# Graph layers: the node half of layer 2 before or after the edge sums

### Which function is being tuned?

```python
# N = 50000 nodes and 50000 edges, 128 features, 50 edge features; dst is sorted
h = relu(layernorm(x))
x = x + gcn(h, src, dst, edge_weight)          # layer 1, weights by node degree
h = relu(layernorm(x))
filt = silu(edge_attr @ We1 + be1) @ We2 + be2
agg  = segment_sum(h[src] * filt, dst)         # layer 2, edge half
node = silu(agg @ Wn1 + bn1) @ Wn2 + bn2       # layer 2, node half
return x + h + node
```

### What does the change do?

In layer 2 the matmul that sums equal keys now writes its result transposed (`fold`), ScalarE copies it, and TensorE multiplies it by the first node weights (`project`), so that `m_table` collects agg @ Wn1, on top of bn1, with which it is now initialised. Layer 2 also loads the node rows of each group, normalises them, forms the base x + h and stores it into the output. The last stage loads only `m_table`, transposes it, applies silu and the second matmul, adds bn2 on VectorE, and adds the result to the output with accumulating DMAs that GpSimd issues. The index of a detoured sum now depends on the tile's place in its pair, so that the spare rows are 2 x 128. The diff, cut to its core:

```diff
@@ edge_layer, sync
+                    def store_base(g, i, b, tiles, n):
+                        sp.wait_ge(base_made, g + 1)
+                        sp.dma_start(node_rows(out, g, tiles), base[0:n, b, 0:tiles, :]).then_inc(base_stored[b], 16)
...
+                            if not isinstance(g, int) or g >= 2:
+                                store_base(g - 2, i - 1, b, K, P)
+                            sp.dma_start(zn[0:n, b, 0:tiles, :], node_rows(z_table[0:N, :], g, tiles)).then_inc(node_in[b], 16)
                     groups(sp, group)
                     if mlp:
-                        for b in range(RING):
-                            nodes_2.load(sp, b, 0, b, K, P)
@@ edge_layer, vector
+                    def node_stats(g, i, b, tiles, n):
+                        dve.wait_ge(node_in[b], i * 16 + 16)
+                        nc.vector.tensor_copy(r_now[0:n, b, 0:tiles], r_all[0:n, bass.ds(g * K, tiles)])
+                        for j in range(tiles):
+                            last = nc.vector.bn_stats(st_n[0:n, j, :], zn[0:n, b, j, 0:D])
+                        steps.link(last)
+
+                    def node_coefficients(g, b, tiles, n):
+                        eps_d = eps_d_all[0:n, bass.ds(g * K, tiles)]
+                        layernorm_coefficients(nc.vector, steps, n, tiles, eps_d, None, st_n, small_n,
+                                               coef_n[:, b, 0, :], coef_n[:, b, 1, :]).then_inc(coef_n_ready, 1)
+
+                    def node_base(g, b, tiles, n):
+                        dve.wait_ge(node_normed, g + 1)
+                        for j in range(tiles):
+                            last = nc.vector.scalar_tensor_tensor(
+                                out=base[0:n, b, j, :], in0=zn[0:n, b, j, 0:D], scalar=r_now[0:n, b, j:j + 1],
+                                in1=base[0:n, b, j, :], op0=ALU.mult, op1=ALU.add)
+                        last.then_inc(base_made, 1)
...
                             if mlp and nxt and k == 2:
                                 norm(g + 1, i + b, 1 - b, nxt, nxt_n)
+                            if mlp and k == 0:
+                                node_stats(g, i, b, tiles, n)
+                            if mlp and k == 1:
+                                node_coefficients(g, b, tiles, n)
+                            if mlp and k == 4:
+                                node_base(g, b, tiles, n)
@@ edge_layer, scalar
+                    def copy_fold(p, b, k, pair, n):
+                        cols = len(pair) * n
+                        act.wait_ge(folded, p + (PAIRS + 2))
+                        act.wait_ge(summed, p + PAIRS)
+                        nc.scalar.activation(sums_t[:, (b + k) % 2, 0:cols], fold_p[(b + k) % 2][:, 0:cols],
+                                             ACT.Copy).then_inc(fold_copied, 1)
...
                             p = g * PAIRS + k
+                            if mlp:
+                                copy_fold(p, b, k, pair, n)
                             if mlp and (to := pair_ahead(g, i, b, k, 2)):
                                 hide(*to)
...
                             if mlp and k == 3 and size(g + 1)[0]:
                                 norm(g + 1, 1 - b, *size(g + 1))
+                            if mlp and tiles == K and k in (2, 3):
+                                node_norm(g, i, b, range((k - 2) * PAIRS, (k - 1) * PAIRS), n, k == 3)
@@ edge_layer, tensor
+                    def fold(p, b, k, pair, n):
+                        bank_, same_ = fold_p[(b + k) % 2], same[0:n, b, k, :]
+                        data = [message[0:n, (b + k) % 2, m, :] for m in range(len(pair))]
+                        pe.wait_ge(message_ready, p + 3)
...
+                            nc.tensor.matmul(bank_[:, 0:2 * P], data[1], same_[:, P:3 * P],
+                                             start=True, stop=False, skip_group_check=True)
+                            last = nc.tensor.matmul(bank_[:, 0:P], data[0], same_[:, 0:P],
+                                                    start=False, stop=True, skip_group_check=True)
...
+                    def project(p, b, k, pair, n):
+                        pe.wait_ge(fold_copied, p + 3)
+                        pe.wait_ge(sums_ready, p + 1)
+                        for m in range(len(pair)):
+                            last = nc.tensor.matmul(pair_sums[(b + k) % 2][0:n, m * D:(m + 1) * D],
+                                                    sums_t[:, (b + k) % 2, m * n:(m + 1) * n], w1n[:, :],
+                                                    start=True, stop=True)
+                        last.then_inc(summed, 1)
...
                             if mlp:
+                                fold(p, b, k, pair, n)
                                 if to := pair_ahead(g, i, b, k, 2):
                                     hide(*to)
                                 if to := pair_ahead(g, i, b, k, 1):
                                     make_filter(*to)
+                                project(p, b, k, pair, n)
+                                continue
@@ last stage, gpsimd
-                nodes_2.pool_program(pool, None, norm, 2)
+                for g in range(NG + 1):
+                    tiles, n = size(g)
+                    b = g % RING
+                    pool.wait_ge(out_ready, g + 1)
+                    pool.dma_start(node_rows(out, g, tiles), branch[0:n, b, 0:tiles, :],
+                                   accum_op=ALU.add).then_inc(rows_out[b], 16)
```

More of the change, by code:

```diff
@@ L36 @@
 PACE = {1: 3, 2: 1}
-ACT_TILES = 8
-AHEAD = {1: 4, 2: 6}
+AHEAD = {1: 4}
 ZW = 132
@@ L44 @@
 assert NG * K == T and NG % 3 == 0 and NG % 2 == 1 and PAIRS > 2
-assert ACT_TILES == K - 2 and RING % 2 == 0 and NG % 2 == 1 and 2 < NG % RING < RING
+assert RING % 2 == 0 and NG % 2 == 1 and 2 < NG % RING < RING
 assert max(AHEAD.values()) <= RING - 2
@@ L322, in _ @@
                                allow_small_or_imprecise_dtypes=True).then_inc(consts_set, 1)
-                nc.gpsimd.iota(spare_row[:, :], [[0, 1]], base=N, channel_multiplier=1,
+                nc.gpsimd.iota(spare_row[:, :], [[0, PAIRS], [P, 2]], base=N, channel_multiplier=1,
                                allow_small_or_imprecise_dtypes=True).then_inc(consts_set, 1)
@@ L336, in _ @@
                 pool_steps.eng = pool
[L337 to L347, removed]
+                pool.wait_ge(weights_in, 16 * 10)
+                pool_steps.link(nc.gpsimd.tensor_copy(rest[:, :], b2e[:, :]))
+                for quadrant in range(3):
+                    pool_steps.link(nc.gpsimd.tensor_copy(b2e_terms[:, 0:D], rest[:, :]))
+                    for at in range(quadrant + 1, 3):
+                        later = slice(at * Q, (at + 1) * Q)
+                        pool_steps.link(nc.gpsimd.tensor_copy(term[later, :], b2e_terms[later, 0:D]))
+                        pool_steps.link(nc.gpsimd.tensor_tensor(rest[later, :], rest[later, :], term[later, :],
+                                                                ALU.subtract))
+                pool_steps.link(nc.gpsimd.tensor_copy(b2e_terms[:, D:2 * D], b2e_terms[:, 0:D]))
                 for b in range(0, AHEAD[1], 2):
@@ L568, in edge_layer @@
                 if mlp:
+                    sums_t = buf("sums_t", [P, 2, 2 * P])
+                    fold_p = [bank(f"fold_p{b}") for b in range(2)]
+                    fold_copied = flag("fold_copied")
+                    zn, base = buf("zn", [P, 2, K, ZW]), buf("base", [P, 2, K, D])
+                    st_n, small_n = buf("st_n", [P, K, 6]), buf("small_n", [P, 4, K])
+                    coef_n, r_now = buf("coef_n", [P, 2, 2, K]), buf("r_now", [P, 2, K])
+                    node_in = [flag(f"node_in{b}") for b in range(2)]
+                    coef_n_ready, node_normed = flag("coef_n_ready"), flag("node_normed")
+                    base_made = flag("base_made")
                     ea = buf("ea", [DE, 2, K * P])
@@ L590, in groups @@
                 def groups(eng, group, per_turn=None):
-                    with eng.Fori(0, NG // 2 - 1) as i:
+                    first = 1 if mlp else 0
+                    for g in range(2 * first):
+                        group(g, g // 2, g % 2, K, P)
+                    with eng.Fori(first, NG // 2 - 1) as i:
                         if per_turn is not None:
-                            steps.enter(i, per_turn)
+                            steps.enter(i, per_turn, first)
                         for b in range(2):
@@ L639, in group @@
                                 sp.dma_start(ea[:, b, held], attr_t[:, at]).then_inc(ea_in[b], 16)
+                            if not isinstance(g, int) or g >= 2:
+                                store_base(g - 2, i - 1, b, K, P)
+                            sp.dma_start(zn[0:n, b, 0:tiles, :], node_rows(z_table[0:N, :], g, tiles)).then_inc(node_in[b], 16)
                     groups(sp, group)
                     if mlp:
-                        for b in range(RING):
```

(154 more changed lines are left out.)

82 lines of the change are left out of this document (33 added, 49 removed).

### Where does the old version spend its time?

How to read it: one execution, slowest core, us unless ns; L and a number is a source line. 1 busy time by engine, 2 the same in 40 slices (tenths; PEclk the granted TensorE clock), 3 DMA queues, 4 the chain that set the end, 5 groups by cost and what they waited for, 6 DMA issues and landing times. The chain is left out here.

```text
span 3241.6 us, 36615 instructions
## 1 busy us (share of the span) xinstructions
PE 1292.9 (40%) x5867; PEld 1005.3 (31%) x5867; DVE 1434.2 (44%) x6645; ACT 888.2 (27%) x2208; POOL 2412.7 (74%) x2658
## 2 busy tenths in 40 slices
PE   5300222222222222222144545353645454554899
PEld 3200122222222222222123434242433343333777
DVE  9999412121212121212134444444444343436888
ACT  7677100000000000000012212122222222224999
POOL 2255688888888888888758888888888888865786
PEclk9755555555555555555555655556556555556999
DMA  2199544444444444444334444444444444445885
GB/s 78 34 395 387 165 83 80 83 80 83 80 83 82 82 82 81 83 81 83 39 70 66 72 65 72 66 71 67 71 67 68 69 70 68 68 111 155 275 284 190
DMA packets 270215, 347.69 MB, mean 107 GB/s; under 512 B 41332, under 2 KB 227672, under 8 KB 270168
## 3 DMA queue, kind: packets, MB, share of 16 engines
q0 software_dynamic: 137600, 104.17, 24.6%
q1 hardware_dynamic: 132568, 243.06, 23.5%
HBM read 191.72 MB, written 155.34 MB: 107 GB/s over the span
## 5 line engine op out<-in xcount | busy, mean ns | idle before, releaser
L683 POOL DMA_INDIRECT m_table<-sums,sums_at x391 | 629.7, 1610 | 151.5 <-issue 114.6
L683 POOL DMA_INDIRECT z_table<-sums,sums_at x391 | 633.3, 1620 | 141.2 <-issue 113.4
L833 ACT ACTIVATE sums<-pair_sums 128x256 f32<-128x256 f32 x392 | 149.7, 382 | 2052.9 <-PE pair_sums L899 1976.8
L895 PE MATMUL pair_sums<-got,same 128*128 128x128 f32 x392 | 154.6, 498 | 1151.1 <-DMA got<-g_table,gather_at 890.9
L657 POOL DMA_INDIRECT got<-z_table,gather_at x391 | 405.3, 1037 | 130.4 <-issue 110.6
L657 POOL DMA_INDIRECT got<-g_table,gather_at x391 | 389.0, 995 | 119.1 <-issue 119.1
L895 PEld LDWEIGHTS pair_sums<-got,same 128*128 128x128 f32 x392 | 98.3, 311 | 1207.2 <-issue 1127.0
L702 DVE COPY gather_at<-dst_i 128x10 int32 (+2 forms) x40 | 7.2, 183 | 900.1 <-DMA got<-g_table,gather_at 895.1
L895 PE MATMUL pair_sums<-message,same 128*128 128x128 f32 x392 | 120.3, 406 | 634.2 <-DVE message L758 634.2
L726 DVE SCALAR_TENSOR_TENSOR junk<-spread,key,before 128x128 bf16<-128x128 int32 (+2 forms) x782 | 321.2, 411 | 0.0
L895 PEld LDWEIGHTS pair_sums<-message,same 128*128 128x128 f32 x392 | 95.6, 300 | 642.9 <-issue 599.4
(11 more groups left out here) (155 smaller groups left out, 3367.2 us busy)
## 6 DMA issues: line engine op xcount, KB each, us to landing
z_table<-zt SPq DMA_DIRECT2D x39, 660.0 KB, 8.6
rows_n<-z_table SPq DMA_DIRECT2D x39, 660.0 KB, 8.3
rows_n<-in_x SPq DMA_DIRECT2D x39, 640.0 KB, 6.6
g_table<-gt SPq DMA_DIRECT2D x39, 640.0 KB, 7.2
spread<-in_src_by_tile SPq DMA_DIRECT2D x195, 128.0 KB
m_table<-zeros SPq DMA_DIRECT2D x195, 128.0 KB
spread<-in_dst_by_tile SPq DMA_DIRECT2D x195, 128.0 KB
mn<-m_table SPq DMA_DIRECT2D x39, 640.0 KB, 6.6
```

Of the source, the lines that this page charges most:

```text
L683: pool.indirect_dma_start(sums_table[:, :], bass.IndirectOffsetOnAxis(sums_at[0:n, b, j:j + 1], axis=0), sums[0:n, b, j, :], None, compute ...
L833: nc.scalar.activation(sums[0:n, b, pair[0]:pair[-1] + 1, 0:D], pair_sums[(b + k) % 2][0:n, 0:len(pair) * D].rearrange("p (j d) -> p j d", ...
L895: last = nc.tensor.matmul(bank_[0:n, 0:D], same_[:, 0:n], data[0], start=True, stop=(len(pair) == 1))
```

### What were the times without the change?

| | us |
|---|---|
| time, median of 3 runs (range) | 3233.76 (3229.79 to 3235.11) |
| profiled execution, span | 3241.6 |
| layer 2, first to last scatter issue | 1676.5 to 2951.7 |
| last stage, first to last transpose | 2964.3 to 3234.6 |

### What was predicted before the run?

GpSimd was taken to pace layer 2 at 32.6 us per group, the change's engine order to lengthen it to about 35.6 us; 115 - 27 - 55 = +33 us gave 3267 us, range 3160 to 3385.

### Faster or slower?

Run time stayed within half a per cent, up by 0.46%.

The changed kernel takes 3247.01 us (median of 5, 3243.7 to 3249.74) against 3235.11 us (3229.79 to 3238.0): the medians differ by 12 us (0.37%). The ratio on record, 1.0046 with a 95% interval of [1.0035, 1.0057], puts the loss at 11 to 18 us. It is slower, by a third to a half of the 33 us that were forecast.

| us | before | after | difference |
|---|---|---|---|
| up to the first scatter of layer 2 | 1676.5 | 1662.8 | -13.7 |
| layer 2, first to last scatter | 1275.2 | 1385.5 | +110.3 |
| last scatter to the end | 289.9 | 199.7 | -90.2 |
| span | 3241.6 | 3248.0 | +6.4 |

The account below looks back on a forecast made before the run.

Parts of the forecast that it names:

- the last stage: After layer 2: falls from 7.1 us per group to 5.7 us, giving back 55 us.
- the traffic: Layer 2: 1.3 MB per group now crosses GpSimd's path, pointing to slower too; no size of its own.
- layer 2's loop: Layer 2: base additions wait for ScalarE's normalisations; about 35.6 us per group, 3 us over GpSimd's pace, +115 us.
- the preload: End of layer 2: preloading node rows, beside which GpSimd waits 26.9 us in ten scatters, goes away: -27 us.
- TensorE's floor: Last stage: TensorE keeps its transposes and second matmul, 5.1 us per group.
- the accumulation: Last stage: accumulating 640 KB per group at 132 GB/s takes 5.0 us, with 1.7 us of loading 6.7 us.
- The other side: Layer 2: TensorE gets full clock, loop about 31.4 us, GpSimd's pace holds, about 3150 us; faster given 0.36.

### Why was the prediction right in direction and too high in size?

**The outcome.** The kernel is slower, by 12 us by the medians, because the node base, put into layer 2, lengthens a group there from 32.65 to 35.47 us (+110 us), and the last stage gives back only 90 us of it. With the base left out of layer 2 a group took 32.78 us and the kernel 3145.94 us. Two limits hold the longer group, each by itself. The order of the engines: VectorE adds the base only when ScalarE has normalised the second half of the nodes, behind the next group's ten tiles, and waits 5.2 us per group. And the traffic: node rows and bases, 1.3 MB per group in two bursts, delay the landing of scatters that GpSimd waits for; the same bytes added to the old kernel cost 85 us (3315.31 us). With all ten tiles normalised early the time stayed at 3245.47 us, without the traffic at 3244.51 us; with both edits it fell to 3156.13 us. The direction and layer 2's loop were forecast rightly; what failed are the sizes of two savings, the preload's and the last stage's.

**Layer 2's loop: right.** The walk through one group's order gave 35.6 us per group and +115 us; the trace has 35.47 us and +110 us, with the wait where the walk had put it. Only its reading as the cause was incomplete: the traffic, told as pointing the same way but given no size, is a second limit of the same height, and that it lies no higher was luck. The two do not add, for a group takes the longer of the two loops.

**The preload: wrong.** The 27 us that GpSimd waited in the old layer 2's last scatters, while eight groups of node rows were preloaded, were read as the preload's cost and taken off the sum. With the node base left out, and so neither a preload nor any other node rows in layer 2, GpSimd still waited 22.1 us in nine of its last scatters, and the last four full groups took 125.8 us against 129.4 us. The changed kernel, which has no preload either, waits 35.1 us in twelve there. The waits belong to the end of layer 2, where hardly any gathers are left to issue between two pairs of scatters; the preload was worth about 4 us. Nor could it be taken off again: the +115 us was the difference between 35.6 us for all groups and an old layer 2 that already held these waits. Without that term the forecast was 115 - 55 = +60 us.

**The last stage: right in sign, mis-sized.** Forecast were 5.7 us per group and -55 us (from 7.1 us per group before; 281 us are 7.2). From its first load to its end the stage took 3248.0 - 3057.1 = 190.9 us, 4.9 us per group, and the part after the last scatter is shorter by 90 us. GpSimd issues its stores faster, every 3.99 us, but the DMA engines lag and work 24 us on. Two terms were too dear. TensorE's floor of 5.1 us came from adding durations of pipelined matmuls, 203 us by the lines, where the engine was busy 147 us, 3.8 us per group. The Trainium skill, "Perfetto Trace Analysis", section "Tensor Engine Instruction (MATMUL, LD_WEIGHTS)", says that the profiler estimates a matmul's end and does not observe it. That durations must not be added up shows in the trace, with 203 us of lines in 147 us; where the true ends lie no run here shows. And the accumulation was priced at 5.0 us per group from 132 GB/s, the rate of layer 2's software queue with rows of about half a KB; with rows of 5 KB it took 126 us of the DMA engines for 25.60 MB, 203 GB/s, or 3.2 us per group. With 1.7 us of loads that is the 4.9 us: full DMA engines, not TensorE, end the stage. With a plain store in place of the accumulation the kernel took 3210.43 us, 37 us less.

**The other side** was to be a full TensorE clock in layer 2. It did not come: the granted clock there is 0.55 (1.2 GHz most of the time) between 1900 and 2800 us, where it was 0.57 before, though TensorE's busy time in the stretch rose from 445 to 580 us.

**In sum:** +115 - 27 - 55 = +33 us against +110 - 90 = +20 us by the stages and +12 us by the medians; the preload and the last stage err in opposite directions, the first making the forecast 27 us too low and the second 35 us too high, so that it is partly luck that the sum lies this near. The early part, 14 us shorter in the changed kernel's profile, is mostly variation between executions: the old kernel with two groups of layer 2 written out took 3227.16 us, no difference beyond its interval, and reached layer 2 3 us sooner than the changed kernel.

### What carries over to other kernels?

Where a queue and the program order each hold a loop, lifting one shows nothing: lift both in one run before either is dropped (here 1.5 and 2.5 us alone, 91 us together). Background bytes cost when they come as a burst in front of something that is waited for; here, cutting 1.3 MB per group into five pieces, with the node rows normalised earlier, made this kernel 3184.63 us, 1.4% below the old one. A wait that falls beside a transfer is not yet caused by it: look at what the engine waits for where the transfer is missing (22.1 us of 26.9 us stayed here). And a floor for a pipelined engine is nearer to its busy time in a stretch than to the sum of its instructions' durations (here 3.8 against 5.2 us per group, and 3.6 us where plain stores left TensorE as the limit).

### What did the runs show of the hardware that was not expected?

An accumulating DMA of 5 KB rows occupies the DMA engines twice as long as a plain store of the same bytes (126 against 63 us for 25.60 MB), and where it shares full engines with loads its landing took a median of 26.2 us, against 6.2 us for the plain store. A burst that another queue sends reaches an indirect DMA: with 1.3 MB per group on the hardware queue, gathers on the software queue landed after 2.7 us in the median and 6.1 us at most in the changed kernel with ten tiles normalised early, and after 2.9 and 6.8 us in the old kernel with the bytes added; in the changed kernel without the bytes it was 2.6 and 4.4 us. The Trainium skill, "DMA: Bandwidth & Descriptors", section "Queues, rings and completion order", says that each DMA engine takes turns between the queues it has work for, a packet at a time; longer landings beside a burst agree with that, though no run here shows the turns themselves.
